# A gather and segment-sum kernel for a graph layer: VectorE's work where the block of nodes changes is rewritten

## The chip, the cores and the metric

The kernel runs on one core of a Trainium2 chip. The metric is the device time of one execution in microseconds (us), and the number given for a kernel is the median of its runs.

## The reference

`x` holds 12,500 nodes of 160 numbers. Each of 200,000 edges gathers a row of its source node, weighs it and adds it to its target node. The targets `dst` are sorted, and low-numbered nodes have more edges than high-numbered ones.

```python
h = jnp.maximum(_layernorm(x, axis=-1), 0.0)
# x1: the nodes h, mixed linearly; s: a second linear mix of h
weight = silu(edge_attr_10 @ W_fc1) @ W_fc2              # per edge, 192
gs, gv = x1s[src], x1v[src]                              # 64 scalars, 32 vectors of 3
mid0a = w0 * gs * e_s
mid0b = w3 * (einsum('euc,ec->eu', gv, e_v) / sqrt(3))
mid1a = w1[:, :, None] * gs[:, :, None] * e_v[:, None, :]
mid1b = w2[:, :, None] * gv * e_s[:, :, None]
agg = segment_sum(concatenate([...]), dst, num_segments=12500) / sqrt(16)
m = linear(agg)                                          # scaled by two per-node numbers
out = x + C_S * s + C_X * linear(m) * sym_mask
```

## The kernel before

**Tiles, pairs, quads.** The edges are cut into 1568 tiles of 128. Two tiles make a pair (784), four a quad (392). For each tile GpSimd gathers 128 rows of the node table with one indirect transfer (`L391`) into `G`, a ring of four pairs. TensorE makes the edges' weights from `lens` (`L801`, then `L819`), ScalarE applies the activation (`L444`) and scales them by the edge attributes (`L461`) into `wts`, also a ring of four pairs. VectorE multiplies gathered rows and weights into `prod` (`L713`, `L714`, `L719`, `L723`) and builds a 0/1 matrix that tells to which node of the current block an edge goes (`hot`, `L704`). TensorE then multiplies the two and so adds the edges to the block's sums in `bank_c` (`L890`).

**Blocks.** The nodes are cut into 98 blocks of 128. The order of the work is not fixed: how often the block changes in each tile is computed from `dst` in the prologue and packed into a word for each quad, a field of 7 bits for each tile. Every engine loads these words (`L254`) and branches on them.

**A change of the block.** When the block changes in a tile, the edges of that tile that lie in the new block are added with a second 0/1 matrix, `hotx`, built by VectorE (`L675`), into the other half of `bank_c` (`L844`). The old sums take several steps, each a change later than the one before: ScalarE copies them to `agg` (`L473`), TensorE transposes them (`L864`), ScalarE copies them to `aggT` (`L469`), TensorE mixes them with the folded weights into `bank_o` (`L852`, `L857`), VectorE adds the node's own part and `x` into `outs` (`output`, `L685` to `L692`), and ScalarE issues the store (`L481`) and fetches a later block of `x` into `xw` (`L488`). TensorE's mix waits for `o_free`, which VectorE gives at `L688`. After the last pair a few such steps are left over for the last blocks.

**VectorE's queue.** `quad` runs `pair` twice. After each pair it takes the two fields of that pair, and if they are not both zero it loops over the two columns (`L736`), for each extracts the field, branches (`L739`) and loops over its changes (`L740`). Register and branch instructions run on the engine's sequencer, in order with the issue of the arithmetic. `take(engine, s)` waits for a semaphore and lowers it; all such waits bear line `L219`. `outs` and `xw` have two buffers each; `outs_free` and `xw_ready` say that they may be used.

## Time and profile before

| | us |
|---|---|
| median of three runs | 2255.87 (2252.66 to 2255.99) |
| the profiled execution | 2257.04 |
| its span, first to last instruction | 2254.7 |
| TensorE busy (matmuls) | 2146.6, 95% |
| ScalarE busy | 1854.4, 82% |
| VectorE busy | 1743.8, 77% |
| GpSimd busy (gathers) | 1583.7, 70% |
| granted TensorE clock, mean | 0.992 |

The first 170 us are a prologue (layer norm, the first linear mixes, the table); the loop over quads follows up to 2238 us, and then the last blocks are finished. Busy shares count arithmetic and transfer instructions alone; a sequencer that works through branches counts as idle. The ends of matmuls are modelled, so a busy TensorE may be waiting in part.

### The profile page before, as it was taken

How to read it: one execution, taken by the hardware profiler on the slowest of the kernel's cores; microseconds unless marked ns; L12 is line 12 of the kernel's file. 1: busy time of each engine (PE TensorE's matmuls, PEld its weight loads, DVE VectorE, ACT ScalarE, POOL GpSimd, SP SyncE). 2: the span in 40 equal slices, each digit the busy share in tenths (PEclk: the TensorE clock that was granted, in tenths of full speed). 3: DMA queues.
4: the chain of work that ended last, by engine and by line, in shares of the span. 5: the costliest groups of instructions: out<-in, count | busy, mean ns of one | idle time of the engine just before them, and what ended most of it. 6: DMA issues, size and time to landing. Idle time of an engine off the chain costs nothing. (4 is left out here: it accounts for less than half of the span.)

```text
span 2254.7 us, 67160 instructions
## 1 busy us (share of the span) xinstructions
PE 2146.6 (95%) x10121; PEld 1484.4 (66%) x10122; DVE 1743.8 (77%) x5505; ACT 1854.4 (82%) x7078; POOL 1583.7 (70%) x1595
## 2 busy tenths in 40 slices
PE   7979999999999999999999999999999999999998
PEld 7956666665666666666666666666666666666665
DVE  8857777777777777877778887787787777878776
ACT  5868888888888888888888888888888888878875
POOL 1057777777777777777777777777777777767763
PEclk9979999999999999999999999999999999999999
DMA  5522222222232233333333333323333233323322
GB/s 183 151 64 69 68 69 69 69 70 71 72 74 73 75 76 74 76 74 76 75 76 75 74 78 78 77 74 77 77 78 76 74 81 75 75 73 77 80 69 57
DMA packets 252917, 176.31 MB, mean 78 GB/s; under 512 B 147965, under 2 KB 223462, under 8 KB 252894
## 3 DMA queue, kind: packets, MB, share of 16 engines
q0 software_dynamic: 75792, 129.45, 21.8%
q1 hardware_dynamic: 147792, 30.28, 6.7%
q10 hardware_dynamic: 29310, 16.31, 2.5%
q8 instruction: 11, 0.18, 0.0%
q14 instruction: 12, 0.10, 0.0%
HBM read 159.80 MB, written 16.05 MB: 78 GB/s over the span
## 5 line engine op out<-in xcount | busy, mean ns | idle before, releaser
L391 POOL DMA_INDIRECT G<-x_table,idx x1568 | 1573.8, 1004 | 579.3 <-issue 378.3
L461 ACT ACTIVATE work<-bank_b,attr 128x96 f32<-128x96 f32 x6272 | 1519.0, 397 | 346.6 <-ACTq L219 331.2
L890 PE MATMUL bank_c<-work 128*128 128x384 f32 x3136 | 1187.9, 499 | 32.8 <-PEq L219 18.7
L890 PEld LDWEIGHTS bank_c<-work 128*128 128x128 f32 x3136 | 547.0, 190 | 345.9 <-issue 163.4
L819 PEld LDWEIGHTS bank_b<-wfc,hid 128*128 128x128 f32 x3148 | 546.5, 191 | 242.3 <-issue 84.7
L819 PE MATMUL bank_b<-wfc,hid 128*128 128x192 f32 x3148 | 647.7, 329 | 26.1 <-PEq L219 26.1
L719 DVE TENSOR_TENSOR work<-work,G 128x256 f32<-128x256 f32 x1568 | 595.0, 421 | 0.0
L713 DVE TENSOR_TENSOR dot<-G,work 128x192 f32<-128x192 f32 x784 | 279.9, 357 | 330.1 <-DVEq L219 281.6
L704 DVE TENSOR_TENSOR work<-iota_f,rel 128x256 f32<-128x256 f32 x785 | 330.2, 421 | 13.6 <-DVEq L219 13.0
L723 DVE TENSOR_REDUCE work<-dot 128x64 f32<-128x192 f32 x784 | 287.1, 366 | 0.0
L714 DVE TENSOR_TENSOR work<-G,work 128x192 f32<-128x192 f32 x784 | 277.8, 354 | 0.0
L444 ACT ACTIVATE hid<-bank_a 128x512 f32<-128x512 f32 x394 | 276.3, 701 | 0.0
L801 PE MATMUL bank_a<-lens,wfc 64*128 64x256 f32 (+1 forms) x1574 | 228.4, 405 | 11.5 <-PEq L219 9.5
L801 PEld LDWEIGHTS bank_a<-lens,wfc 64*128 64x128 f32 x1574 | 139.7, 187 | 66.8 <-issue 59.6
L675 DVE TENSOR_SCALAR hotx<-iota_f,rel,nb 128x128 f32<-128x128 f32 x97 | 35.8, 370 | 71.0 <-DVEq L219 62.3
L844 PE MATMUL bank_c<-work,hotx 128*128 128x384 f32 x194 | 84.5, 518 | 1.1 <-PEq L219 1.1
L784 PE MATMUL bank_c<-wn,work 128*128 128x128 f32 (+1 forms) x588 | 78.3, 270 | 0.0
L857 PE MATMUL bank_o<-fold,aggT 96*128 96x64 f32 x588 | 77.0, 268 | 0.0
L784 PEld LDWEIGHTS bank_c<-wn,work 128*128 128x128 f32 x588 | 75.2, 196 | 0.4 <-ACT work L417 0.3
L857 PEld LDWEIGHTS bank_o<-fold,aggT 96*128 96x128 f32 x588 | 74.1, 193 | 0.0
L852 PEld LDWEIGHTS bank_o<-fold,aggT 96*128 96x128 f32 x196 | 32.0, 190 | 59.9 <-issue 54.5
L469 ACT COPY aggT<-bank_t 96x512 f32<-96x512 f32 x98 | 62.8, 640 | 8.9 <-ACTq L219 8.9
(89 smaller groups left out, 659.8 us busy)
## 6 DMA issues: line engine op xcount, KB each, us to landing
G<-x_table,idx POOLq DMA_INDIRECT x1568
lens<-in_len_T SPq DMA_DIRECT2D x396, 20.0 KB
xin<-in_x SPq DMA_DIRECT2D x14, 560.0 KB, 5.5
x_table<-nodes SPq DMA_DIRECT2D x14, 560.0 KB, 3.3
xw<-in_x ACTq DMA_DIRECT2D x98, 80.0 KB
out<-outs ACTq DMA_DIRECT2D x97, 80.0 KB
idx<-in_src_q SPq DMA_DIRECT2D x396, 2.0 KB
attr<-in_attr_q SPq DMA_DIRECT2D x394, 8.0 KB
```

The costliest lines, as they stand in the source:

```text
L391: pool.indirect_dma_start(out=G[:, n, j, :], out_offset=None, in_=x1, in_offset=bass.IndirectOffsetOnAxis(ap=idx[:, s, h * 2 + j:h * 2 + j ...
L444: nc.scalar.activation(hid[:, s, :], bank_a[s][:], ACT.Silu).then_inc(hid_ready, 1)
L461: op = nc.scalar.activation(wts[:, r, j, c, :], bank_b[h][:, col:col + MID], ACT.Copy, scale=attr[:, s, 2 * h + j, c:c + 1])
L704: return nc.vector.tensor_tensor(hot[:, n], iota_f[:].unsqueeze(1).to_broadcast([P, 2, P]), rel[:, cols].unsqueeze(2).to_broadcast([P, 2, ...
L713: nc.vector.tensor_tensor(dot[:, h], gv, wts[:, n, :, 1:4, S:MID], ALU.mult).then_inc(dot_done, 1)
L714: op = nc.vector.tensor_tensor(prod[:, n, :, 1:4, S:MID], gv, wts[:, n, :, 0:1, S:MID].to_broadcast([P, 2, 3, V]), ALU.mult)
L719: op = nc.vector.tensor_tensor(prod[:, n, j, :, 0:S], wts[:, n, j, :, 0:S], G[:, n, j, 0:S].unsqueeze(1).to_broadcast([P, 4, S]), ALU.mult)
L723: nc.vector.tensor_reduce(prod[:, n, :, 0, S:MID], dot[:, h].rearrange("p j c u -> p j u c"), AX.X, ALU.add).then_inc(prod_ready, 1)
L784: op = nc.tensor.matmul(to[:, :, S * k:S * k + width], hT[:, b % 2, P * k:P * (k + 1)], wn[:, k, :, 0:width], start=True, stop=True, skip_ ...
L801: return nc.tensor.matmul(bank_a[s][:, a:z], wfc1[h:h + HALF, :], lens[h:h + HALF, a:z], start=True, stop=True, skip_group_check=True)
L819: op = nc.tensor.matmul(bank_b[h][:, 2 * MID * j:2 * MID * (j + 1)], hid[:, s, P * (2 * h + j):P * (2 * h + j + 1)], wfc2[:], start=True, ...
L890: op = nc.tensor.matmul(bank_c[:, bass.ds(q, 1), 0:FEAT].rearrange("p o f -> p (o f)"), hot[:, n, j, :], prod[:, n, j].rearrange("p c f -> ...
```

## The change

There are four edits, all around a change of the block.

1. *One loop.* VectorE no longer loops over the two columns with a loop over changes inside. It adds the two fields and runs one loop over the pair's changes; in each iteration it works out from the counter whether the change belongs to the later column.
2. *Operands of `hotx`.* The target numbers stay unshifted in `dst_f` (the integers of `dst_i` converted in place), and `nb` is indexed with the number of the new block, not with the number of the change within its tile.
3. *The output.* The two scaled halves of `bank_o` are computed into two buffers, one with the node's own part and one with `x` added, independent of each other. One drain follows, then the two adds. Before, the second instruction read the first one's result, with a drain between them and another behind.
4. *Semaphores.* `outs_free` and `xw_ready` become one, `io_ready`, for which VectorE waits first. ScalarE's four waits stay, but it makes all of them and raises `io_ready` ahead of issuing the store; `outs_free` was raised ahead of the store and `xw_ready` behind it.

```diff
+        dst_f = dst_i[:].bitcast(fp32)
...
-            def store(b, q, rows):
+            def stored():
                 take(act, out_ready)
                 take(act, out_stored, 16)
-                act.sem_inc(outs_free, 1)
+
+            def fetched():
+
+                take(act, xw_loaded, 16)
+                act.sem_inc(io_ready, 1)
+
+            def store(b, q, rows):
                 act.dma_start(out[bass.ds(b * P, rows), :],
...
             def fetch_x(b, q):
-                take(act, xw_loaded, 16)
-                act.sem_inc(xw_ready, 1)
...
                         with act.If(k > 4):
+                            stored()
                             store((k - 5).with_bounds(min_val=0, max_val=NB - 2), q1, P)
                             act.nop()
+                        fetched()
                         fetch_x((k - 3).with_bounds(min_val=0, max_val=NB - 2), q1)
...
+                stored()
+                if k - 4 < NB:
+                    fetched()
                 store(k - 5, (k - 1) % 2, P if k - 5 < NB - 1 else LASTN)
                 if k - 3 < NB:
                     fetch_x(k - 3, (k - 3) % 2)
-                if k - 3 == NB - 1:
-                    take(act, xw_loaded, 16)
-                    act.sem_inc(xw_ready, 1)
...
-            nc.vector.tensor_scalar(nb[:, 0:NB], iota_f[:, 0:NB], -float(P), -float(P), ALU.mult, ALU.add)
+            nc.vector.tensor_scalar(nb[:, 0:NB], iota_f[:, 0:NB], -float(P), None, ALU.mult)
...
-            nc.vector.tensor_copy(rel[:, 0:TILES], dst_i[:])
-            dve.drain()
-            nc.vector.scalar_tensor_tensor(out=rel[:, 0:TILES], in0=wb[:, 0:TILES], scalar=-float(P), in1=rel[:, 0:TILES],
+            nc.vector.tensor_copy(dst_f, dst_i[:])
+            dve.drain()
+            nc.vector.scalar_tensor_tensor(out=rel[:, 0:TILES], in0=wb[:, 0:TILES], scalar=-float(P), in1=dst_f,
                                            op0=ALU.mult, op1=ALU.add)
...
-                nc.vector.tensor_scalar(hotx[:], iota_f[:], rel[:, last_col], nb[:, offset], ALU.subtract,
+                nc.vector.tensor_scalar(hotx[:], iota_f[:], dst_f[:, col], nb[:, window], ALU.subtract,
                                         ALU.is_equal).then_inc(hotx_ready, 1)
 
             def output(b, q):
+                dve.wait_ge(io_ready, 2).then_inc(io_ready, -1)
                 take(dve, o_ready)
-                dve.wait_ge(xw_ready, 2).then_inc(xw_ready, -1)
-                take(dve, outs_free)
...
-                nc.vector.scalar_tensor_tensor(out=tmp[:], in0=bank_o[:, 0:D], scalar=uauc[:, 0, bass.ds(b, 1)], in1=sc,
-                                               op0=ALU.mult, op1=ALU.add)
+                nc.vector.scalar_tensor_tensor(out=parts[:, 0, :], in0=bank_o[:, 0:D], scalar=uauc[:, 0, bass.ds(b, 1)],
+                                               in1=sc, op0=ALU.mult, op1=ALU.add)
+                nc.vector.scalar_tensor_tensor(out=parts[:, 1, :], in0=bank_o[:, D:2 * D],
+                                               scalar=uauc[:, 1, bass.ds(b, 1)], in1=xq,
+                                               op0=ALU.mult, op1=ALU.add).then_inc(o_free, 1)
                 dve.drain()
-                nc.vector.scalar_tensor_tensor(out=tmp[:], in0=bank_o[:, D:2 * D], scalar=uauc[:, 1, bass.ds(b, 1)],
-                                               in1=tmp[:], op0=ALU.mult, op1=ALU.add).then_inc(o_free, 1)
-                dve.drain()
-                nc.vector.tensor_tensor(to[:, 0:S], tmp[:, 0:S], xq[:, 0:S], ALU.add)
+                nc.vector.tensor_tensor(to[:, 0:S], parts[:, 0, 0:S], parts[:, 1, 0:S], ALU.add)
...
-                        with dve.Fori(0, 2) as j:
-                            m = dve.snap((two >> (j * FIELD)) & ((1 << FIELD) - 1))
-                            col = dve.snap(g * BT + (s * QT + 2 * h) + j).with_bounds(min_val=0, max_val=TILES - 1)
-                            with dve.If(m > 0):
-                                with dve.Fori(0, m) as i:
-                                    entered(enter(), bass.ds(col, 1),
-                                            bass.ds(i.with_bounds(min_val=0, max_val=NB - 1), 1))
-                                dve.nop()
+                        first = dve.snap(two & ((1 << FIELD) - 1))
+                        with dve.Fori(0, dve.snap((two >> FIELD) + first)) as i:
+                            later = ((i - first + (1 << FIELD)).with_bounds(min_val=0, max_val=2 * (1 << FIELD) - 1)) >> FIELD
+                            col = dve.snap(g * BT + (s * QT + 2 * h) + later).with_bounds(min_val=0, max_val=TILES - 1)
+                            k = enter()
+                            entered(k, bass.ds(col, 1), bass.ds(k, 1))
                         dve.nop()
```

## Rows read from the trace of the kernel before

**Rows 1.** Stretches: length, busy us of TensorE, its loads, VectorE, ScalarE, GpSimd (instructions)

```profile
360.00:1160.00 800.00, 765.32 (x3378) 514.92 (x3377) 618.73 (x1951) 677.93 (x2651) 612.56 (x616) 1.00 0.30 73
1160.00:2138.00 978.00, 958.89 (x4477) 658.11 (x4476) 778.51 (x2463) 819.44 (x3160) 724.54 (x715) 1.00 0.31 76
2055.20:2124.10 68.90, 68.89 (x337) 48.05 (x335) 56.41 (x181) 57.78 (x221) 49.94 (x51) 1.00 0.32 80
2138.10:2225.30 87.20, 82.92 (x383) 54.46 (x382) 64.10 (x204) 66.59 (x252) 53.66 (x57) 1.00 0.29 72
```

**Rows 2.** Stretches, `L675` (one for each change), then `L704` (one for each pair)

```profile
1160.00:2138.00 978.00, 24.61 (x65) 1.00 0.31 76
2138.10:2225.30 87.20, 2.41 (x8) 1.00 0.29 72
...
2138.10:2225.30 87.20, 11.84 (x28) 1.00 0.29 72
```

**Rows 3.** GpSimd: waits in 360:1160 (us, times, longest), then its group in 1160:2138

```profile
POOL G L391 <- issue: 156.3, 513, 0.3
POOL G L391 <- POOLq L219: 31.4, 103, 0.3
...
L391 POOL DMA_INDIRECT G<-x_table,idx x715 | 725.4, 1015 | 253.8 <-issue 167.4 <-POOLq L219 84.9 <-DVE work L719 1.4
```

**Rows 4.** TensorE in order of time, one span of four pairs

```profile
2101.55 1.56 PE L890 MATMUL bank_c<-work 128*128 128x384 f32 x4
...
2112.75 1.24 PE L890 MATMUL bank_c<-work 128*128 128x384 f32 x3
```

**Rows 5.** VectorE in order of time, late change; idle time before in brackets

```profile
2212.95 0.35 DVE L675 TENSOR_SCALAR hotx<-iota_f,rel,nb 128x128 f32<-128x128 f32 x1 [1.96 <-DVEq L219]
2213.64 0.38 DVE L685 SCALAR_TENSOR_TENSOR tmp<-bank_o,uauc,nodes 128x160 f32<-128x160 f32 x1 [0.34 <-DVEq L219]
2214.20 0.39 DVE L688 SCALAR_TENSOR_TENSOR tmp<-bank_o,uauc,tmp 128x160 f32<-128x160 f32 x1 [0.18 <-issue]
...
2215.13 0.29 DVE L692 TENSOR_TENSOR outs<-tmp,xw 128x96 f32 x1
2215.71 0.36 DVE L713 TENSOR_TENSOR dot<-G,work 128x192 f32<-128x192 f32 x1 [0.29 <-DVEq L219]
2215.99 0.35 DVE L714 TENSOR_TENSOR work<-G,work 128x192 f32<-128x192 f32 x1
...
2217.54 0.35 DVE L713 TENSOR_TENSOR dot<-G,work 128x192 f32<-128x192 f32 x1
```

**Rows 6.** The same view of another change

```profile
1804.47 0.35 DVE L675 TENSOR_SCALAR hotx<-iota_f,rel,nb 128x128 f32<-128x128 f32 x1 [0.35 <-DVEq L219]
...
1806.50 0.29 DVE L692 TENSOR_TENSOR outs<-tmp,xw 128x96 f32 x1
1807.81 0.36 DVE L713 TENSOR_TENSOR dot<-G,work 128x192 f32<-128x192 f32 x1 [1.02 <-DVEq L219]
```

**Rows 7.** Sequencer instructions of two lines: duration ns least/median/most

```profile
L736 DVEq FUSED_REGOPS  x194: 51/51/51, 338.1 to 2224.5; - x194
L736 DVEq ALU_OP  x194: 40/42/45, 339.3 to 2227.7; - x194
L736 DVEq COMPARE_BRANCH  x194: 50/54/72, 339.4 to 2227.7; - x194
...
L739 DVEq ALU_OP  x388: 45/49/53, 338.2 to 2224.7; - x194
L739 DVEq COMPARE_BRANCH  x194: 43/53/63, 338.4 to 2224.7; - x194
```

**Rows 8.** All engines in order of time, at the last outputs

```profile
2243.22 0.35 ACTq L481 DMA_DIRECT2D out<-outs  x1
...
2243.96 0.38 DVE L685 SCALAR_TENSOR_TENSOR tmp<-bank_o,uauc,nodes 128x160 f32<-128x160 f32 x1 [4.38 <-DVEq L219]
2244.42 0.38 DVE L688 SCALAR_TENSOR_TENSOR tmp<-bank_o,uauc,tmp 128x160 f32<-128x160 f32 x1
```

More of the change, by code:

```diff
@@ L79, in gnn_kernel @@
         xw = sb("xw", [P, 2, D])
-        tmp = sb("tmp", [P, D])
+        parts = sb("parts", [P, 2, D])
         nvs = sb("nvs", [P, 3, NB])
@@ L211, in gnn_kernel @@
         out_ready = sem("out_ready")
-        outs_free = sem("outs_free")
         out_stored = sem("out_stored")
         xw_loaded = sem("xw_loaded")
-        xw_ready = sem("xw_ready")
+        io_ready = sem("io_ready")
         def take(eng, s, n=1):
@@ L670, in _, with carried @@
             dve.sem_inc(o_free, 1)
-            dve.sem_inc(outs_free, 1)
-            def carried(last_col, offset):
+            def carried(col, window):
                 take(dve, hotx_free)
-                nc.vector.tensor_scalar(hotx[:], iota_f[:], rel[:, last_col], nb[:, offset], ALU.subtract,
+                nc.vector.tensor_scalar(hotx[:], iota_f[:], dst_f[:, col], nb[:, window], ALU.subtract,
                                         ALU.is_equal).then_inc(hotx_ready, 1)
             def output(b, q):
+                dve.wait_ge(io_ready, 2).then_inc(io_ready, -1)
                 take(dve, o_ready)
-                dve.wait_ge(xw_ready, 2).then_inc(xw_ready, -1)
-                take(dve, outs_free)
                 to = outs[:, q, :] if isinstance(q, int) else outs[:, bass.ds(q, 1), :].rearrange("p o f -> p (o f)")
@@ L684, in output, with entered @@
                 sc = nodes[:, bass.ds(b + SC, 1), :].rearrange("p o f -> p (o f)")
-                nc.vector.scalar_tensor_tensor(out=tmp[:], in0=bank_o[:, 0:D], scalar=uauc[:, 0, bass.ds(b, 1)], in1=sc,
-                                               op0=ALU.mult, op1=ALU.add)
+                nc.vector.scalar_tensor_tensor(out=parts[:, 0, :], in0=bank_o[:, 0:D], scalar=uauc[:, 0, bass.ds(b, 1)],
[3 more added lines that the diff above has]
+                                               op0=ALU.mult, op1=ALU.add).then_inc(o_free, 1)
                 dve.drain()
-                nc.vector.scalar_tensor_tensor(out=tmp[:], in0=bank_o[:, D:2 * D], scalar=uauc[:, 1, bass.ds(b, 1)],
-                                               in1=tmp[:], op0=ALU.mult, op1=ALU.add).then_inc(o_free, 1)
-                dve.drain()
-                nc.vector.tensor_tensor(to[:, 0:S], tmp[:, 0:S], xq[:, 0:S], ALU.add)
+                nc.vector.tensor_tensor(to[:, 0:S], parts[:, 0, 0:S], parts[:, 1, 0:S], ALU.add)
                 nc.vector.tensor_tensor(to[:, S:D].rearrange("p (u c) -> p c u", c=3),
-                                        tmp[:, S:D].rearrange("p (c u) -> p c u", c=3),
-                                        xq[:, S:D].rearrange("p (c u) -> p c u", c=3), ALU.add).then_inc(out_ready, 1)
-            def entered(k, col, offset):
-                carried(col, offset)
+                                        parts[:, 0, S:D].rearrange("p (c u) -> p c u", c=3),
+                                        parts[:, 1, S:D].rearrange("p (c u) -> p c u", c=3), ALU.add
+                                        ).then_inc(out_ready, 1)
+            def entered(k, col, window):
+                carried(col, window)
                 with dve.If(k > 3):
```

## The prediction, made before the changed kernel ran

> **What bounds the kernel now.** I read the profile by stretches first, because the input is sorted and its density of block changes is not constant: there are 97 changes, few early and one in every four pairs of tiles at the end. [rows 1] gives each engine's busy time in four stretches of the main loop, [rows 2] how many changes and pairs some of them hold, [rows 3] what GpSimd waited for.
>
> From 360 to 1160 us GpSimd is the pace: 616 gathers take 612.6 us and it idles 156.3 + 31.4 = 187.7 us, which is 0.30 us before each one and never more (longest 0.3) [rows 1, 3]. Together that is 800.3 of 800 us. A change on VectorE is absorbed completely here.
>
> From 1160 to 2138 us (65 changes) GpSimd has 715 gathers, 725.4 us busy and 253.8 us idle; 715 x 0.30 = 214.5 is its own gap, so 39.3 us are real stalls, for a buffer that VectorE frees late [rows 2, 3]. TensorE is busy 958.9 of 978 us, so it idles visibly for only 19.1 us [rows 1].
>
> From 2138.1 to 2225.3 us there are eight change instructions, hence seven spans of 12.46 us with four pairs each (28 `L704`) [rows 2]. Just before, in 2055.2 to 2124.1 us, TensorE is busy 68.89 of 68.90 us [rows 1], and the same work of four pairs and a change passes it in 2112.75 - 2101.55 = 11.2 us [rows 4]. So 11.2 us is TensorE's floor, and something else costs the last spans over a microsecond each. [Rows 5] show it: VectorE sits 1.96 us before `L675` and then runs the output and the next pair with no long wait. Its pair takes 2217.54 - 2215.71 = 1.83 us at full pace; 4 x 1.83 = 7.3, and the change itself costs the rest, 12.46 - 7.3 = 5.1 us. VectorE is the bound of that stretch, mostly through its instruction stream and not its arithmetic.
>
> **The change part by part.** *One loop over the pair.* With a change in the first column, `L675` comes after only 0.35 us of idling but `L692` to the next `L713` takes 1807.81 - 1806.50 = 1.31 us [rows 6]; with the change in the second column those are 1.96 us and 2215.71 - 2215.13 = 0.58 us [rows 5]. The difference behind, 0.73 us, is the sweep over the unused column; in front it is 1.61 us, of which some belongs to the word's load. A sweep is one `L736` address step, its counter and branch, and two `L739` steps and their branch: 51 + 42 + 54 + 2 x 49 + 53 = 298 ns of instructions [rows 7]; the other 0.43 us of the 0.73 are issue gaps and taken branches. The sweep stands behind the output when the change is in the first column and in front of `hotx` when it is in the second. The new loop has none. It adds two steps before the loop (first count, sum) and two or three in it (which column, its index, the window's number), and drops some of the old ones. At about 50 ns each by [rows 7] plus a gap, an added step costs 0.08 us, so I charge 0.25 us net against a sweep of 0.73 to 1.0 us: a saving of 0.6 us as a low case, 1.0 as a high one, 0.8 taken, since the worst spans are those with the longer sweep.
>
> *Two halves and one drain.* `L685` and `L688` start 2214.20 - 2213.64 = 0.56 us apart because a drain lies between [rows 5]. Without one, two neighbours of similar size, `L713` and `L714`, start 2215.99 - 2215.71 = 0.28 us apart [rows 5]; I take 0.28, saving 0.28 us. The second drain and the two adds stay as they are. `o_free` is then given 0.28 us earlier too. Lower bound of the saving is 0.56 - 0.38 = 0.18 us, if the second waits for the first to end (0.38 us).
>
> *One semaphore.* One wait of three goes. The idle before `L685` is 0.34 us for three waits and the addresses [rows 5], so 0 to 0.11 us is saved; I take 0.1. ScalarE now waits for the store before, the output and the x block, signals, and only then issues the store. Queued behind these waits are the store, the next x fetch and then the scalings of the next quad, for which VectorE waits; but it is the same four waits at the same change as before, and within the loop the x block was asked for a whole span (over 11 us) earlier. So in the loop I cost this at nothing. At the end it gains, see below.
>
> *The rest* (`dst_f` in place of `rel` for the carried column, `nb` without its offset, the copy in the prologue) changes operands and no count or size of instructions: nothing.
>
> Together VectorE's price of a change falls by 0.8 + 0.28 + 0.1, about 1.2 us (0.8 to 1.5).
>
> *Where it lands.* End stretch: VectorE's span becomes 12.46 - 1.2 = 11.26 us, about TensorE's 11.2 [rows 4], so both now set the pace and the span falls to about 11.3: 7 x 1.15 = 8 us. Middle stretch: the most to be had is GpSimd's 39.3 us of stalls, but TensorE would have to pass through its own idle time, 19.1 us visible. At 65 changes x 1.2 = 78 us VectorE gives up more than enough; TensorE is the limit. I take three quarters of its idle time, 14 us; nothing at one end and 39 at the other remain as bounds. Early stretch: 0.
>
> Final outputs: in [rows 8] ScalarE issues the store at 2243.22 (0.35 us), and VectorE's `L685` starts at 2243.96, behind the signal that follows the store. That signal now stands ahead of it, so `L685` can start about 0.6 us earlier (0.74 less the time of the waits themselves); `L685` to `L688` is 0.46 us there and becomes 0.28, which TensorE's next mix waits for. That is 0.8 us on each of the first two of the last three outputs and 0.3 us on the third, which waits for TensorE instead: 2 us.
>
> Sum: 8 + 14 + 0 + 2 = 24 us. The profiled execution took 2257.04 us (span 2254.7 and 2.3 around it), which gives 2233; the median of the three runs is 1.2 us below it, so 2232 us.
>
> The rule "The DRAIN you can't avoid" in the Trainium skill's page "VectorE: DVE Perf Modes" speaks against the second edit: it says that every VectorE instruction is followed by a flush of the pipeline whatever waits stand in the program, that this can't be skipped, and that the number of instructions is what counts; here that number stays five. By it nothing would be gained by dropping the drain, and the time would be the 2238 us of the third rival below. [Rows 5] disagree: `L714` starts 0.28 us after an `L713` that lasts 0.36.
>
> **The rivals.** *All stalls go.* If the apparent saturation of TensorE in the middle is mostly matmuls waiting behind a late VectorE (their ends are modelled, so idle time can hide in busy time), the middle gives up to 39 us: 2256 - 8 - 39 - 2 = 2207. For it: 39.3 us of stalls; against it: the 11.2 us floor. 14%.
>
> *TensorE takes the bound at once.* If its own stream of branches at a change, not VectorE's lateness, makes the middle's 19.1 us, only the end stretch (half of it, 4 us) and the final outputs are gained: 2250. Without the former it is 2254 and lost in the spread. For it: TensorE is at 98% of the middle. 12% for a small gain, 8% for none that can be told.
>
> *The drain is not worth anything.* `L685` to `L688` stays 0.56 us. Then a change saves 0.9, the end gives 7 x 0.9 = 6.3, the middle 14 x 0.9/1.2 = 10.5 and the outputs 1.5: 18.3 us, 2238. 8%.
>
> *The new loop's steps cost more than the sweep* (slower). Every iteration now computes column and window in front of `hotx`, where TensorE and ScalarE wait for it. It turns at +1.2 us a change, some 15 steps of 0.08 us; [rows 7] show steps of 42 to 54 ns, and the new text has about five. At double that (+1.2 us net) the end stretch gives 7 x 1.2 = 8 us more and the middle, where VectorE already stalls GpSimd, perhaps half of 65 x 1.2 = 39: 2256 + 8 + 39 - 2 = 2301. 6%.
>
> **How the numbers follow.** My forecast has 52%, with its own range 2222 to 2242 (end 6 to 9, middle 6 to 23, outputs 1 to 2). The range for 8 in 10 reaches down to 2210, which takes in about half of the first rival, and up to 2252, over the third and the second and the near part of no change; what is left out is 7 + 5 + 6 = 18%. This kernel's measurement tells a change from none at about 0.2% (4.5 us). Faster by more: 52 + 14 + 12 + 8 = 86%; within: 8%; slower: 6%.
>
> **What would show it.** In the changed profile: the idle before `hotx`, 1.96 us at worst, falls to about 1 us, and is alike for both columns; the next pair starts about 0.6 us after the last add whatever the column; the first two output instructions start about 0.28 us apart; the last spans are 11.3 us; GpSimd's stalls beyond 0.30 us a gather in the middle shrink from 39 to about 25 us; the last three outputs start 0.6 us sooner after ScalarE's copies. The forecast is wrong if the middle's stalls hardly move, with TensorE at the same busy time, or if they vanish altogether.

## The result, and the profile after the change

| | before | after |
|---|---|---|
| median, us | 2255.93 (2252.66 to 2258.38, 4 runs) | 2231.81 (2230.17 to 2232.92, 4 runs) |
| ratio of the medians | | 0.9893, 95% interval 0.9876 to 0.9911 |
| the profiled execution, us | 2257.04 (span 2254.7) | 2230.17 (span 2228.3) |

The change is worth 24 us, 1.1%; 2232 was predicted. The total is right, but some terms are off and cancel, and one effect that was not in the sum costs about as much as the forecast gave to the end stretch. One run of the kernel before, beside the repeats below, took 3588 us at a mean granted clock of 0.557 and is left out everywhere.

The changed kernel by stretches (length, then busy us of TensorE, its loads, VectorE, ScalarE, GpSimd, each with its instructions; clock, DMA share, GB/s). The second and third are chosen to hold the same changes as those of [rows 1, 2], and the rows of `L680` (`hotx`) and `L709` (`hot`) below them say so:

```profile
360.00:1160.00 800.00, 765.23 (x3356) 512.10 (x3355) 613.65 (x1935) 671.73 (x2632) 614.43 (x610) 1.00 0.31 73
1160.00:2112.00 952.00, 941.57 (x4438) 655.15 (x4437) 770.94 (x2448) 812.02 (x3137) 727.83 (x712) 1.00 0.33 78
2123.80:2200.80 77.00, 77.00 (x379) 55.66 (x378) 65.44 (x204) 66.45 (x252) 53.23 (x56) 1.00 0.33 79
...
1160.00:2112.00 952.00, 23.21 (x65) 1.00 0.33 78
2123.80:2200.80 77.00, 3.65 (x8) 1.00 0.33 79
...
2123.80:2200.80 77.00, 11.79 (x28) 1.00 0.33 79
```

Against [rows 1]: the seven last spans, which took 87.2 us with TensorE busy for 82.92, now take 77.0, and TensorE is busy for all 77.00 of them. The middle shortens from 978 to 952 us, and TensorE's idle time in it from 19.1 to 10.4. But in the first 800 us GpSimd gets through 610 gathers where it had got through 616.

VectorE of the changed kernel in order of time, one late change (start, duration, idle time before in brackets):

```profile
2178.72 0.56 DVE L680 TENSOR_SCALAR hotx<-iota_f,dst_i,nb 128x128 f32<-128x128 f32 x1 [1.00 <-DVEq L219]
2179.28 0.38 DVE L689 SCALAR_TENSOR_TENSOR parts<-bank_o,uauc,nodes 128x160 f32<-128x160 f32 x1
2179.59 0.38 DVE L691 SCALAR_TENSOR_TENSOR parts<-bank_o,uauc,xw 128x160 f32<-128x160 f32 x1
2180.15 0.23 DVE L695 TENSOR_TENSOR outs<-parts 128x64 f32 x1 [0.17 <-issue]
2180.29 0.28 DVE L696 TENSOR_TENSOR outs<-parts 128x96 f32 x1
2180.80 0.38 DVE L718 TENSOR_TENSOR dot<-G,work 128x192 f32<-128x192 f32 x1 [0.23 <-DVEq L219]
```

The idle time before `hotx` is 1.00 us where [rows 5] had 1.96. The next pair starts 2180.80 - 2180.29 = 0.51 us after the last add; it was 0.58 in [rows 5] and 1.31 in [rows 6]. The two halves start 2179.59 - 2179.28 = 0.31 us apart, not 0.56. Not every change is like this one. Of the 94 with an output, 80 have at most 0.35 us of idling before `hotx` and 12 have 0.9 to 1.02; the next pair starts 0.43 to 0.59 us after the last add in 76, and about 1.0 us after it in 18.

GpSimd's gathers of the changed kernel: the group in 360:1160, in 1160:2112, and in the whole execution (count, busy us, mean ns, idle us before them with what ended it). They answer to [rows 3]:

```profile
L391 POOL DMA_INDIRECT G<-x_table,idx x610 | 615.7, 1009 | 185.9 <-issue 155.7 <-POOLq L219 29.9 <-DVE work L724 0.3
L391 POOL DMA_INDIRECT G<-x_table,idx x712 | 729.4, 1024 | 224.5 <-issue 177.2 <-POOLq L219 47.2
L391 POOL DMA_INDIRECT G<-x_table,idx x1568 | 1588.2, 1013 | 539.9 <-issue 390.5
```

The same group of the kernel before, in 360:1160 and in the whole execution:

```profile
L391 POOL DMA_INDIRECT G<-x_table,idx x616 | 614.0, 997 | 187.7 <-issue 156.3 <-POOLq L219 31.4
L391 POOL DMA_INDIRECT G<-x_table,idx x1568 | 1573.8, 1004 | 579.3 <-issue 378.3
```

These two whole-execution rows hold the account of the change. (The 1583.7 us in the table of before are all that GpSimd does; the gathers alone are 1573.8.) GpSimd is one queue, so the time up to the end of its last gather is the gathers' busy time plus the idle time before them plus 79 us of other work and waiting at the start, which is the same in both kernels. Idle time falls by 579.3 - 539.9 = 39.4 us: nearly all of it stalls for a buffer that VectorE frees late. Busy time rises by 1588.2 - 1573.8 = 14.4 us: the same 1568 instructions take longer. What is left, 1.4 us, lies almost all between the last gather and the end, which are 22.3 us apart before and 21.1 after. 39.4 - 14.4 + 1.4 = 26.4 us, which is the difference of the two spans. The prediction knew the first kind of term and the shorter end, and not the longer gathers.

Last, all engines of the changed kernel at the second of the last three outputs, which answers to [rows 8]:

```profile
2218.44 0.58 ACT L469 COPY aggT<-bank_t 96x512 f32<-96x512 f32 x1 [5.03 <-ACTq L219]
2218.87 0.35 ACTq L487 DMA_DIRECT2D out<-outs  x1
...
2219.07 0.38 DVE L689 SCALAR_TENSOR_TENSOR parts<-bank_o,uauc,nodes 128x160 f32<-128x160 f32 x1 [4.17 <-DVEq L219]
...
2219.37 0.37 DVE L691 SCALAR_TENSOR_TENSOR parts<-bank_o,uauc,xw 128x160 f32<-128x160 f32 x1
```

`L689` starts 0.20 us after the issue of the store; the distance in [rows 8] was 0.74. From ScalarE's copy to `L689` it is 2219.07 - 2218.44 = 0.63 us. Before, that copy started at 2242.87, so it was 1.09, and the output starts 0.46 us sooner after it where 0.6 was forecast.

### The profile page after: what moved, and what is told of

The parts are those of the page before. It is cut to its first block and busy times, and to the rows that moved or that the text cites. A ratio compares the mean times of both kernels' runs of the same rounds, so it can differ in the third digit from the quotient of the medians.

```text
span 2228.3 us, 65892 instructions
## 1 busy us (share of the span) xinstructions
PE 2136.6 (96%) x10121; PEld 1489.7 (67%) x10122; DVE 1741.9 (78%) x5505; ACT 1851.2 (83%) x7078; POOL 1598.0 (72%) x1595
## 5 line engine op out<-in xcount | busy, mean ns | idle before, releaser
L391 POOL DMA_INDIRECT G<-x_table,idx x1568 | 1588.2, 1013 | 539.9 <-issue 390.5
L822 PE MATMUL bank_b<-wfc,hid 128*128 128x192 f32 x3148 | 646.3, 328 | 15.3 <-PEq L219 15.1
L709 DVE TENSOR_TENSOR work<-iota_f,rel 128x256 f32<-128x256 f32 x785 | 327.5, 417 | 30.0 <-DVEq L219 28.8
L867 PEld LDWEIGHTS bank_t<-ident,agg 128*96 128x96 f32 x392 | 46.5, 127 | 32.0 <-issue 19.3
```

What stands on the lines that cost most here:

```text
L391: pool.indirect_dma_start(out=G[:, n, j, :], out_offset=None, in_=x1, in_offset=bass.IndirectOffsetOnAxis(ap=idx[:, s, h * 2 + j:h * 2 + j ...
L709: return nc.vector.tensor_tensor(hot[:, n], iota_f[:].unsqueeze(1).to_broadcast([P, 2, P]), rel[:, cols].unsqueeze(2).to_broadcast([P, 2, ...
L822: op = nc.tensor.matmul(bank_b[h][:, 2 * MID * j:2 * MID * (j + 1)], hid[:, s, P * (2 * h + j):P * (2 * h + j + 1)], wfc2[:], start=True, ...
```

## The experiments

Twelve more measurements were made, two of them repeats, in four groups: the three single edits and the drain put back; the repeats and the nop; the half sums and half gathers; the few issues. Kernels of one group shared a chip and its runs of the kernel before, and each ratio is to those (medians 2258.70, 2256.39, 2253.16 and 2257.50 us). The ratios are those on record; they differ from the quotient of the two medians by up to 0.0017. "Price" is VectorE's price of a change: from the pair's `hot` to the next pair's first product, less the 0.33 us that lie between the two without a change, as a mean over all 97 changes. "Last spans" is the typical length of a span of four pairs and a change at the end (12.33 before; the mean of [rows 2], 12.46, holds a longer one). Busy and idle are the whole-execution group of the gathers, as above. Price, last spans, busy and idle come from the one profiled execution.

| kernel | median us (runs) | ratio to before, 95% | price | last spans | gathers busy | idle |
|---|---|---|---|---|---|---|
| before | 2255.93 (4) | | 3.91 | 12.33 | 1573.8 | 579.3 |
| after | 2231.81 (4) | 0.9893 (0.9876 to 0.9911) | 2.46 | 11.00 | 1588.2 | 539.9 |
| loop only | 2230.71 (4) | 0.9874 (0.9859 to 0.9889) | 2.93 | 11.19 | 1573.2 | 554.4 |
| halves only | 2254.74 (12) | 0.9984 (0.9975 to 0.9993) | 3.49 | 11.83 | 1574.0 | 569.0 |
| semaphore only | 2254.94 (11) | 0.9989 (0.9980 to 0.9998) | 3.78 | 12.22 | 1579.1 | 570.1 |
| after, drain back | 2221.26 (5) | 0.9837 (0.9824 to 0.9851) | 2.89 | 11.12 | 1558.7 | 559.9 |
| after, again | 2231.55 (4) | 0.9894 (0.9878 to 0.9909) | 2.47 | 11.00 | 1588.8 | 539.0 |
| drain back, again | 2220.97 (5) | 0.9847 (0.9833 to 0.9861) | 2.89 | 11.13 | 1561.7 | 557.5 |
| after, nop there | 2235.26 (5) | 0.9913 (0.9899 to 0.9927) | 2.47 | 11.00 | 1587.6 | 542.6 |
| after, few issues | 2229.10 (4) | 0.9874 (0.9857 to 0.9890) | 2.48 | 11.00 | 1584.3 | 543.6 |

The profiled executions of "halves only" (2244.78 us), "semaphore only" (2249.74) and "nop there" (2230.64) are the fastest of their kernels, 2.9 to 7.9 us below the next, so their last two columns don't describe a typical run; the price and the last spans hardly depend on it.

### Each edit alone, and one edit undone

**The loop only.** Edits 1 and 2 on the kernel before; the output and the semaphores stay as they were.

```diff
-                        with dve.Fori(0, 2) as j:
-                            m = dve.snap((two >> (j * FIELD)) & ((1 << FIELD) - 1))
...
+                        first = dve.snap(two & ((1 << FIELD) - 1))
+                        with dve.Fori(0, dve.snap((two >> FIELD) + first)) as i:
...
```

> The kernel before with the first two edits alone (one loop over the pair's changes, with its operands); output and semaphores as before. Theory (VectorE's price of a change is what was saved, and the loop is most of it): VectorE's price of a change, from L704 to the next L713 beyond the usual 0.33 us, was 3.91 us on average before and 2.46 us with all edits; the loop alone should bring about 1.07 of these 1.45 us, spans at the end of about 11.25 us instead of 12.3, and about three quarters of the gain: 2239 us. Rival A (TensorE becomes the bound at once, so the last steps bring nothing): the whole gain but for the final outputs, 2234 us. Rival B (the signal ahead of the store and the shorter output matter more, because TensorE's mix waits for o_free): less than half of the gain, 2245 us or more.

Measured 2230.71 us, a ratio of 0.9874: 28 us less than the 2258.70 of its group, the whole gain of the change. That is more than the three quarters of the theory, and more even than rival A's gain. The price of a change falls from 3.91 to 2.93, by 0.98 us. Of the kernel with the loop only, VectorE in order of time at a late change, then the group of `hotx`:

```profile
2176.13 0.35 DVE L676 TENSOR_SCALAR hotx<-iota_f,dst_i,nb 128x128 f32<-128x128 f32 x1 [1.00 <-DVEq L220]
2176.80 0.38 DVE L686 SCALAR_TENSOR_TENSOR tmp<-bank_o,uauc,nodes 128x160 f32<-128x160 f32 x1 [0.33 <-DVEq L220]
2177.37 0.38 DVE L689 SCALAR_TENSOR_TENSOR tmp<-bank_o,uauc,tmp 128x160 f32<-128x160 f32 x1 [0.18 <-issue]
...
2178.18 0.29 DVE L693 TENSOR_TENSOR outs<-tmp,xw 128x96 f32 x1
2178.70 0.36 DVE L714 TENSOR_TENSOR dot<-G,work 128x192 f32<-128x192 f32 x1 [0.23 <-DVEq L220]
...
L676 DVE TENSOR_SCALAR hotx<-iota_f,dst_i,nb 128x128 f32<-128x128 f32 x97 | 33.9, 349 | 24.9 <-DVEq L220 13.9 <-issue 9.7
```

The idle time before `hotx` is already 1.00 us and the pair behind follows after 0.52 us. The same group of the kernel before shows what is gone, 71.0 - 24.9 = 46 us of idling in 97 changes:

```profile
L675 DVE TENSOR_SCALAR hotx<-iota_f,rel,nb 128x128 f32<-128x128 f32 x97 | 35.8, 370 | 71.0 <-DVEq L219 62.3 <-issue 8.0
```

The gathers are busy for 1573.2 us (1573.8 before), and their idle time falls by 24.9 us. Here the prediction's picture, fewer stalls and nothing else, holds as it stands.

**The halves only.** Edit 3 on the kernel before.

```diff
+                nc.vector.scalar_tensor_tensor(out=parts[:, 0, :], ...)
+                nc.vector.scalar_tensor_tensor(out=parts[:, 1, :], ..., in1=xq, ...).then_inc(o_free, 1)
                 dve.drain()
-                nc.vector.scalar_tensor_tensor(out=tmp[:], ..., in1=tmp[:], ...).then_inc(o_free, 1)
-                dve.drain()
```

> The kernel before with the third edit alone (two independent halves, one drain). Theory: the first two output instructions start 0.28 us apart instead of 0.56, a change costs VectorE 0.28 us less, the final outputs 0.2 us each less: 2251 us (2248 to 2254). Rival (no gain by dropping a drain): 0.56 us apart and 2256 us. Rival B (o_free is what counts): 2245 us.

Measured 2254.74 us, 0.9984, so about 4 us. Locally the edit does more than was forecast, 0.42 us a change where 0.28 was expected. VectorE of this kernel in order of time:

```profile
2179.56 0.38 DVE L685 SCALAR_TENSOR_TENSOR parts<-bank_o,uauc,nodes 128x160 f32<-128x160 f32 x1 [0.34 <-DVEq L219]
2179.87 0.39 DVE L687 SCALAR_TENSOR_TENSOR parts<-bank_o,uauc,xw 128x160 f32<-128x160 f32 x1
2180.43 0.22 DVE L691 TENSOR_TENSOR outs<-parts 128x64 f32 x1 [0.17 <-issue]
```

The halves start 0.31 us apart (0.56 before). The first add starts 2180.43 - 2179.87 = 0.56 us behind the second half.

**The semaphore only.** Edit 4 on the kernel before.

```diff
+                dve.wait_ge(io_ready, 2).then_inc(io_ready, -1)
                 take(dve, o_ready)
-                dve.wait_ge(xw_ready, 2).then_inc(xw_ready, -1)
-                take(dve, outs_free)
```

> The kernel before with the fourth edit alone (one semaphore, raised ahead of the store). Theory: 0.1 us less at a change on VectorE, and 0.6 us less on each of the first two final outputs: 2253.5 us (2252 to 2255), with L685 of the last outputs starting about 0.6 us sooner after ScalarE's copy. Rival (ScalarE's earlier waits hold up its scalings): slower than before, 2258 us or more.

Measured 2254.94 us, 0.9989, so 2 to 4 us. The price falls by 0.135 us. The end behind the last pair takes 15.3 us instead of 16.8, so a good part of this edit's gain lies there.

**The drain put back.** The whole change, with a drain between the two halves again.

```diff
                 nc.vector.scalar_tensor_tensor(out=parts[:, 0, :], in0=bank_o[:, 0:D], scalar=uauc[:, 0, bass.ds(b, 1)],
                                                in1=sc, op0=ALU.mult, op1=ALU.add)
+                dve.drain()
                 nc.vector.scalar_tensor_tensor(out=parts[:, 1, :], ...)
```

> The changed kernel with a drain put back between the two independent halves; everything else as changed. Theory: the halves start 0.56 us apart again, a change costs VectorE 0.28 us more; at the end, where TensorE holds the spans at 11.0 us, part of it is hidden: 2235 us (2233 to 2237). Rival (a drain costs nothing, every instruction is flushed anyway): 2232 us and the same distance with and without it.

This is the miss. VectorE's price rises by 0.43 us as it should, the last spans grow from 11.00 to 11.12, and the kernel is 10 us faster than the change: 2221.26 us, 0.9837 (0.9824 to 0.9851), the fastest of all that keep the whole computation. The two intervals are far apart. Idle time of the gathers rises by 20.0 us, but their busy time falls by 29.5. The fewer stalls of the changed kernel are real, and longer gathers take more than that back. Nine tenths of the 29.5 us are in the gathers of the first tile of a pair, which take 1.052 us in the mean with the change and 1.018 with the drain back; those of the second tile take 0.974 and 0.970.

### Is it real, and is it the place of the code or the delay?

The change and the drain were run again beside a kernel that has a `nop` where the other has the drain. A nop shifts the instructions behind it like a drain but doesn't hold them back: in the trace the halves start 0.31 us apart with it, as in the changed kernel.

> The changed kernel, unaltered, on the same chip as the next two. It took 0.9893 of the time before on another chip, and the changed kernel with the drain put back 0.9837 on that of the experiments, although its last spans are longer (11.12 us instead of 11.00) and its price of a change on VectorE is 0.43 us higher. Theory P (phase: where the gathers fall against the other engines' instructions makes GpSimd's gather instructions longer or shorter, 1588 us here against 1559 us there, and GpSimd paces the first half): this kernel again 2230 to 2235 us with about 1588 us of gathers, and 5 to 13 us slower than the one with the drain. Rival (the chips differ): both kernels within 3 us of each other here.

> The changed kernel with a drain put back between the two halves, run again beside the unaltered one. Theory P: about 2221 us again, gathers about 1559 us busy in its profile, and the difference to the unaltered kernel lies in GpSimd's gather durations. Rival (a lucky run or chip): 2230 us or more. Second rival (the drain itself helps, by giving way to another engine at a change): the difference grows with the number of changes, not with the number of gathers.

```diff
                                                in1=sc, op0=ALU.mult, op1=ALU.add)
+                dve.nop()
                 nc.vector.scalar_tensor_tensor(out=parts[:, 1, :], ...)
```

> The changed kernel with an instruction of VectorE's sequencer that does nothing, in place of the drain of the last one: the same number of instructions in the same places, and no waiting. If the place of the code is what counts (the loop's branches and loads fall on other addresses), this takes about 2221 us like the one with the drain. If the drain's delay is what counts, or the phase that follows from it (theory P), it does not: then anything between 2221 and 2235 us, with the gathers' busy time telling which, most likely 2232 us as unaltered, since a nop moves the halves by less than 0.1 us.

Measured 2231.55, 2220.97 and 2235.26 us. The 10 us are reproducible, and the nop doesn't bring them; so it is not where the code lies but that VectorE is held back. The nop's kernel even takes 4 us more than the change; why isn't known. VectorE with the drain back, the drain and the second half with its register steps (duration ns least/median/most), then its gathers in 360:1160:

```profile
2169.14 0.38 DVE L689 SCALAR_TENSOR_TENSOR parts<-bank_o,uauc,nodes 128x160 f32<-128x160 f32 x1 [0.21 <-issue]
2169.87 0.38 DVE L692 SCALAR_TENSOR_TENSOR parts<-bank_o,uauc,xw 128x160 f32<-128x160 f32 x1 [0.35 <-issue]
...
L691 DVEq DRAIN  x98: 390/397/553, 546.6 to 2215.8; - x98
...
L692 DVEq FUSED_REGOPS  x188: 57/65/71, 547.0 to 2192.0; - x188
...
L692 DVEq ALU_OP  x94: 45/45/45, 547.1 to 2191.9; - x94
...
L391 POOL DMA_INDIRECT G<-x_table,idx x618 | 611.7, 990 | 188.4 <-issue 152.7 <-POOLq L219 35.7
```

and those gathers of the change run again:

```profile
L391 POOL DMA_INDIRECT G<-x_table,idx x610 | 614.7, 1008 | 185.9 <-issue 153.9 <-POOLq L219 31.7 <-DVE work L724 0.3
```

The halves are 0.73 us apart here and were 0.56 in [rows 5], although the drain lasts 0.40 us in both. In the loop three register steps (the 188 + 94 of `L692`, over 94 changes) stand behind the drain here and one stood there, and they too wait for it. At the last outputs, outside the loop and without such steps, the halves start 0.46 us apart in both.

In the same 800 us, in which nothing but GpSimd sets the pace, one kernel issues 618 gathers of 990 ns and the other 610 of 1008. The idle time before one is 0.305 us in both. Times of the main loop by pairs, from one pair's `hot` to another's, in us (one profiled execution each; busy time of the gathers of those pairs in brackets):

| pairs | before | after | after, again | drain back, again | loop only |
|---|---|---|---|---|---|
| 80 to 200 | 314.0 (240.1) | 315.1 (241.4) | 314.1 (240.9) | 312.6 (239.3) | 312.2 (239.0) |
| 200 to 326 | 326.7 (250.6) | 331.1 (254.8) | 332.0 (255.2) | 325.5 (248.6) | 328.8 (252.0) |
| 326 to 455 | 339.6 (257.5) | 339.6 (261.0) | 337.1 (258.4) | 332.9 (254.3) | 333.6 (255.0) |
| 455 to 784 | 919.0 (665.5) | 890.0 (671.5) | 892.9 (675.2) | 893.7 (661.0) | 897.9 (667.8) |

Between the change and the kernel with the drain back nearly all of the difference lies in pairs 200 to 455, where GpSimd is the pace for the most part and only 27 of the 97 changes lie. In pairs 455 to 784, with 64 changes, the two are within 4 us of each other. So the difference doesn't grow with the number of changes, as the second rival of the repeat had it.

### Are SyncE's transfers the cause of the long gathers?

In the changed kernel 975 of the 1568 gather instructions take 0.94 or 0.95 us, most of the others anything up to 1.22, and 59 take 1.5 or 1.9. The long ones are often those during which SyncE issues two or more of its transfers, on average 0.23 us over the shortest; the others are 0.05 over it. So the issues of two of SyncE's three loads of a quad were taken out, those of `lens` and `attr`; that of `idx`, the row numbers which the gathers read, stays.

```diff
-                        load_len(s % BQ, g * LQ + (s + 4))
+                        sp.sem_inc(len_loaded[s % BQ], 16)
...
-                        load_attr(s % BQ, g * LQ + (s + 2))
+                        sp.sem_inc(attr_loaded[s % BQ], 16)
```

> The changed kernel with SyncE's transfers of edge lengths and attributes left out inside the loop (the first two quads' values stay in use; the semaphores are raised in their place), so that SyncE issues one transfer a quad and not three. In the traces a gather instruction is 0.15 to 0.23 us longer when two or more of SyncE's transfers are issued during it, and 0.03 us with none. Theory (these issues, crowded or spread by the phase of the other engines, lengthen GpSimd's gathers): the gathers' busy time falls from 1588 us by about 40 us to 1550, and the time to 2200 to 2222 us. Rival (both follow from the phase, the issues do nothing to a gather): gathers at 1575 us or more, time 2225 us or more.

Measured 2229.10 us. The group of the gathers in this kernel:

```profile
L391 POOL DMA_INDIRECT G<-x_table,idx x1568 | 1584.3, 1010 | 543.6 <-issue 392.4
```

Two thirds of the issues are gone and the gathers are 3.9 of 29.5 us shorter; by the bounds set beforehand (1575 us, 2225 us) the rival holds. So the `lens` and `attr` transfers are not the main cause. The `idx` issues are not ruled out. VectorE releases them with its multiplications, and from 170 us on, the gathers during which one is issued take 1.11 us in the mean with the change (187 gathers, the others 1.00), 1.10 with the few issues (184, the others 1.00), but 1.06 in the kernel before (216, the others 0.99) and 1.03 to 1.04 with the drain back (199 and 211, the others 0.99). This is again a coincidence, and no run tests it. Nor does any run test whether VectorE's own instructions disturb a gather. What lengthens the gathers when VectorE runs a little ahead stays open.

### Which engine sets the last spans?

In both kernels, the matmul that sums a tile's edges (`L890` in the kernel before) takes two of the four 96-column parts of `prod`, so 192 columns in place of 384.

```diff
-                op = nc.tensor.matmul(bank_c[:, bass.ds(q, 1), 0:FEAT].rearrange("p o f -> p (o f)"),
-                                      hot[:, n, j, :], prod[:, n, j].rearrange("p c f -> p (c f)"),
+                op = nc.tensor.matmul(bank_c[:, bass.ds(q, 1), 0:2 * MID].rearrange("p o f -> p (o f)"),
+                                      hot[:, n, j, :], prod[:, n, j, 0:2].rearrange("p c f -> p (c f)"),
```

> The kernel before, with TensorE's sum of each tile (L890) over 192 instead of 384 columns: half of each block's sums is left out. This takes about 0.65 us a pair off TensorE. Theory (VectorE holds the last spans of before, TensorE those of the changed kernel): the last spans stay at 12.3 us, and the time falls little, to 2240 to 2253 us. Rival (TensorE holds both): the last spans fall to about 10.5 us.

> The changed kernel with the same work left out of TensorE (sum of each tile over 192 columns). Theory: TensorE no longer holds the last spans at 11.0 us; VectorE then would, at 4 x 1.83 + 3.2 = 10.5 us, near GpSimd's 10.35: last spans 10.5 us, 2205 to 2218 us, and the gain over the kernel before with the same cut is 30 us or more, against 24. Rival (VectorE still holds them at 11.0): spans and time as in the changed kernel, 2228 to 2232 us.

Measured 2241.21 us (0.9943 of before, 0.9921 to 0.9965) and 2215.74 (0.9817, 0.9800 to 0.9833). Seven last spans of the kernel before with the half sum, then the pairs in them:

```profile
2126.50:2212.80 86.30, 72.73 (x384) 54.66 (x384) 63.70 (x204) 66.78 (x254) 54.04 (x57) 0.96 0.29 73
...
2126.50:2212.80 86.30, 11.87 (x28) 0.96 0.29 73
```

and of the changed kernel with the half sum:

```profile
2114.50:2188.30 73.80, 66.32 (x379) 51.59 (x378) 63.67 (x203) 65.70 (x253) 56.69 (x56) 1.00 0.33 83
...
2114.50:2188.30 73.80, 11.74 (x28) 1.00 0.33 83
```

The spans of the kernel before (but for one of 14.24 us with the lower clock) shrink only from 12.33 to 12.02 us although TensorE is now idle for 13.6 of 86.3 us: VectorE held them. Those of the changed kernel shrink from 11.00 to 10.54, with TensorE idle for 7.5 of 73.8: TensorE had held them. So the change moved the bound of the end stretch from VectorE to TensorE. What holds these spans at 10.54 us is not VectorE, as the theory had it, but GpSimd. Its gathers in them are

```profile
L391 POOL DMA_INDIRECT G<-x_table,idx x56 | 56.7, 1012 | 17.1 <-issue 15.3 <-POOLq L219 1.8
```

and 56.7 + 17.1 = 73.8 us, the whole stretch, with 0.305 us before each gather. VectorE alone would take 10.54 us or less.

The whole gain of the change with a relieved TensorE is 2241.21 - 2215.74 = 25.5 us, hardly more than the 24 without. At least 30 had been expected. The gathers show why: they are 1565.6 us busy in the one and 1585.2 in the other, so 19.6 us are paid back on GpSimd here too. In both, the mean granted clock is 0.970 where it is 0.992 and 0.993 with the full sum; TensorE falls to its lower level of 1.2 GHz for a few microseconds at some 18 places, which blurs both totals.

### How much does GpSimd hide?

In both kernels only the first tile of each pair is gathered; the other tile's half of `G` keeps ones.

```diff
-                            for j in range(2):
+                            for j in range(1):
...
-                                ).then_inc(gathered[n * 2 + j], 16)
+                                ).then_inc(gathered[n], 16)
```

> The kernel before with one of the two gathers of each pair left out (the second tile of a pair is multiplied with constant rows), which frees GpSimd entirely. Theory (GpSimd paces only the first part, and VectorE's lateness at a change reaches TensorE, too): 2150 to 2200 us, the last spans still at about 12.3 us.

> The changed kernel with one of the two gathers of each pair left out. Theory: last spans 11.0 us, and, because a change now costs 1.45 us less on VectorE and nothing is hidden behind GpSimd, a gain over the kernel before with the same cut of 20 to 40 us. Rival (GpSimd's stalls were the way by which VectorE's lateness cost time; TensorE, once GpSimd is out, does not care): a gain under 12 us, of which 8 at the end and 2 in the final outputs.

Measured 2181.99 us (0.9674 of before, 0.9658 to 0.9690) and 2136.70 (0.9470, 0.9454 to 0.9486). The first 800 us of each, the kernel before with half the gathers first:

```profile
360.00:1160.00 800.00, 793.67 (x3601) 547.98 (x3599) 655.31 (x2067) 714.69 (x2799) 355.26 (x323) 1.00 0.19 44
```

```profile
360.00:1160.00 800.00, 799.30 (x3664) 560.47 (x3663) 668.44 (x2106) 728.14 (x2852) 342.40 (x329) 1.00 0.19 45
```

TensorE, busy for 765.3 of these 800 us in [rows 1], now fills them to 793.67 and to 799.30: GpSimd was the pace there. Without it the change is worth 2181.99 - 2136.70 = 45.3 us instead of 24, more than the 20 to 40 expected. By the profiled executions, pairs 80 to 455 take 929.4 us in the one and 914.8 in the other, 14.6 us less; with all gathers they took 980.3 and 985.8, 5.5 us more. So what GpSimd's pace swallows lies for the most part there.

## Why the prediction was right, and where it was not

That the total came out at 2232 is in good part luck: two terms were off by about 8 us each, in opposite directions.

**The bounds of the stretches: right.** The half sums show that VectorE held the last spans before, the half gathers that GpSimd held the first 800 us. TensorE takes over the end after the change; the forecast had it and VectorE level there.

**One loop, 0.8 us: low.** It is 0.98 us alone, the high case. The worst idle time before `hotx` fell to the 1.00 us named; the pair behind follows after 0.43 to 0.59 us for the forecast 0.6 in 76 of 94 changes, but after 1.0 in the other 18. The added steps seem to cost less than the 0.25 us net that I charged (no run has them alone), and this edit alone brings as much as the whole change.

**Two halves, 0.28 us: low, with a step missed.** It is 0.42 us alone. The halves start 0.31 us apart, which is 0.25 saved where 0.28 was taken. But I left "the second drain and the two adds as they are". The last add started 2215.13 - 2214.20 = 0.93 us behind the second half in [rows 5] and starts 2180.29 - 2179.59 = 0.70 behind it now.

**One semaphore, 0.1 us: about right** at 0.135. Together a change costs 1.45 us less (the three alone add up to 1.54), at the upper end of the 0.8 to 1.5 that were given.

**The end stretch, 8 us: 10.2.** The seven spans went from 87.2 to 77.0. TensorE's floor is 11.00 us, and not the 11.2 of [rows 4]: a stretch that the profile shows as filled, as that one was, may still hold matmuls that wait.

**The middle, 14 us: mis-sized.** Over 65 changes the gain is 22 us once it is set to the same number of gathers: 978 / 715 = 1.368 us a gather before, 952 / 712 = 1.337 after, and the difference times 714. GpSimd's stalls beyond 0.30 us a gather went from 39.3 to 224.5 - 213.6 = 10.9 us, where 25 was forecast. I had held TensorE's visible idle time (19.1 us, now 10.4) for a cap and taken three quarters of it, and it was no cap. That was the first rival's mechanism, and it came true for the most part: 28.4 of the 39.3 us of stalls went. Of these the longer gathers took some back: 725.4 / 715 = 1.015 us before and 729.4 / 712 = 1.024 after, 7 us over 712, which leaves 21.

**The early stretch, 0: wrong, 8 us lost.** This is the step that failed. "A change on VectorE is absorbed completely here" holds for VectorE's time and not for GpSimd's: 616 - 610 = 6 gathers fewer in the same time, at 800 / 610 = 1.31 us each. Each gather instruction takes longer (1009 for 997 ns), and the sum had no term for that. The trace confirms it on the same work: the 612 gathers of pairs 88 to 394 are busy for 609.8 us before and 617.6 after, with 186.5 us of idling in both. (The table by pairs shows 5.5 us for pairs 80 to 455, because from pair 394 on some stalls already go.) Over the whole execution the longer gathers are the 14.4 us above.

**Final outputs, 2 us: right.** From the last pair to the end 16.8 us became 14.8.

The terms measured are -8 + 22 + 10.2 + 2.0 = 26.2 us against a span difference of 26.4. Two errors of about 8 us, the early stretch and the middle, cancelled each other.

**The rivals.** *All stalls go* was right on most of the middle's stalls and missed, like the forecast, the longer gathers, so its 2207 was too low. *TensorE takes the bound at once* falls: the middle gave 22 us. *The drain is not worth anything* falls as it was meant: with the drain back the halves start 0.73 us apart and the price of a change rises by 0.43 us. The prediction set beside it the rule of the Trainium skill ("VectorE: DVE Perf Modes", "The DRAIN you can't avoid") that the flush can't be skipped, and left out that the same section says that a next instruction which isn't held starts earlier. The trace agrees with that exception, at 0.31 us from start to start for a duration of 0.38, and not with the rule as the prediction gave it. But the kernel is 10 us faster with it. The dropped drain is worth less than nothing in this kernel, by another mechanism than the rival's. *The new loop's steps cost more* falls: it is the loop that pays.

**What stays open.** Why the gather instructions take longer in the changed kernel. Shown: it is reproducible, it hangs on the delay and not on the place of the code, it lies mostly where GpSimd is the pace and in the gathers of first tiles, and it isn't the issues of the `lens` and `attr` transfers. Not tested: the issues of `idx`, and VectorE's own instructions. The loop alone doesn't cause it (1573.2 us busy). The two other edits on top of the loop remove 14.5 us of GpSimd's idle time (554.4 to 539.9) and add 15.0 us to the gathers, so they bring nothing together. That the relative timing of VectorE's stream and the gathers matters fits all of this, but it is argued and was not isolated.

**The best version** is the change with the drain put back between the halves: 2221 us in both tries, 1.5 to 1.6% faster than the kernel before and 0.5% faster than the change.

## What to carry to other kernels

Where an engine's instructions come one by one in a fixed queue, do its account as busy plus idle over the whole execution: it closes here to the microsecond once the start and the end are added, and shows at once that a gain in waiting was partly paid with longer instructions. A loop over a fixed small number of columns with an empty iteration can cost more than the arithmetic it surrounds; one loop over the real count was worth a whole per cent. Test each edit alone and each edit undone: of three edits that all did locally what they should, one carried the gain, and a second had better be taken back.

## What the runs showed of the hardware

- The same indirect gather instruction on GpSimd took 994 ns in the mean in one kernel and 1013 in another that differs from it only by a drain, a delay of 0.43 us in VectorE's stream at 97 places; over 1568 gathers that is 29.5 us.
- Two independent `scalar_tensor_tensor` of 128x160 start 0.31 us apart at a duration of 0.38 us. With a drain of 0.40 us between them it was 0.46 us, and more where register steps stand behind the drain: 0.56 with one of them (the kernel before) and 0.73 with three (the changed one).
- A late change had 1.96 us of idle time before `hotx` with the loop over two columns and 1.00 with one loop, a difference of 0.96 us, which is what a sweep over a column with no change in it costs there less the new loop's added steps.
- With the half sum TensorE's mean granted clock was 0.970 in both kernels, against 0.992 and 0.993 with the full one. TensorE, idle for more of the time there (13.6 of 86.3 us in the last spans of the kernel before, where it had been idle for 4.3 of 87.2), dropped to 1.2 GHz some 18 times, mostly for 3.4 or 6.8 us, once for 10.2.
- GpSimd idles 0.305 us before a gather that waits for nothing else; 56 of them with 56.7 us of work fill 73.8 us.
